# A gated cross-attention and SwiGLU block on one core: two loads of residual tiles go from SyncE's queue to ScalarE's, and GpSimd's bias additions and layernorm roots are interleaved by tile

## The chip, the cores and the metric

The kernel runs on one core of a Trainium2 chip. The metric is device time in microseconds (us) of one execution. Five engines work side by side, each with its own instruction queue that is carried out in order: TensorE (PE; its weight loads are shown as PEld), VectorE (DVE), ScalarE (ACT), GpSimd (POOL) and SyncE (SP), which here issues DMAs and computes nothing. They signal each other by semaphores: an instruction that waits for one holds back everything behind it on its engine.

## What is computed

```python
# x (8, 512, 512), ctx (8, 77, 512), mask (8, 1, 512, 77); 16 heads of 32; hidden 1536
x = x + tanh(g_xattn[0]) * attention(layernorm(x), ctx, ctx, mask)   # q, k, v, o projections with biases
x = x + tanh(g_ffn[0]) * swiglu(layernorm(x))                        # down(silu(gate(x)) * up(x))

def layernorm(x):
    return (x - mean(x)) / sqrt(var(x) + 1e-5)
```

The weights of the SwiGLU are integers times 1/127.

## The kernel before

The eight batches run one after another, 512 tokens each, as four tiles (t = 0 to 3) of 128 tokens by 512 features. Products are kept accurate by splitting each float32 operand into a high and a low float16 part; the high part is written by ScalarE, the low part by VectorE, and so a projection is two or three matmuls per 128 features.

A first stretch scales and splits the weights, computes keys and values and does the attention of batch 0. Then a loop runs over b = 1 to 6, and the last batch (b = 7) and its SwiGLU follow written out. One pass b has 16 slots. In slots 0 to 11 TensorE does gate and up chunk s of the SwiGLU of batch b-1 (12 hidden chunks of 128) between the scores and weighted sums of the attention of batch b; in slots 12 to 15 it does the down projection of batch b-1, one tile per slot. After the slots come `project(b)`, the output projection of the attention, tile by tile, and `front(b+1)`, the query projection of the next batch (four chunks, from the transposed first layernorm of batch b+1) with its first scores. The next pass starts with gate chunk 0 of batch b, which needs the whole second layernorm of batch b, transposed.

So at the end of pass b these steps follow each other for each tile t, all through the buffer x1, which holds the residual stream:

- VectorE adds the down projection of batch b-1 to x1 (`output_tile`, L987), SyncE stores the tile (`store`, L387), and when the store has landed the tile of x of the next batch is loaded into the same place (`load_residual`, L391, on semaphore `res_loaded[t]`).
- GpSimd adds the output bias to it (`residual`, L546).
- VectorE adds the projected attention (`residual_tile`, L912) and takes mean and variance (L882, L889).
- GpSimd computes 1/sqrt(var + eps) (`layernorm_scale2`, an add at L511 and a power at L514).
- VectorE normalises (`apply_layernorm2`, L899), ScalarE writes the high part (`high_layernorm`, L633), VectorE the low part (`low_layernorm`, L905), and SyncE issues the DMA transpose of the tile (`turn_layernorm`, L365), four of which TensorE waits for.

What sets the order is the order in which each engine's queue is written. VectorE goes: residual tile 0, residual tile 1, normalise 0, residual tile 2, normalise 1, low 0, residual tile 3, normalise 2, low 1, normalise 3, low 2, low 3. GpSimd goes: bias of tiles 0 to 3, then the roots of tiles 0 to 3. ScalarE goes: the high parts of the first layernorm of batch b+1 (slot 15), the high parts of the second layernorm of batch b, and the copies of the query chunks out of PSUM (`copy_q`, L643). SyncE goes, from slot 13: store 0, store 1, load 0, store 2, load 1, the four transposes of the first layernorm of batch b+1, load 2, store 3, load 3, the four transposes of the second layernorm of batch b. In pass 0 and in the last one the residual tiles come by one load long before.

Of the kernel before, what the change touches and what calls it, by code (L numbers as in the profile page):

```python
# [20 lines left out]
ALU = mybir.AluOpType  # L21
# [7 lines left out]
B, S, D = 8, 512, 512  # L29
# [4 lines left out]
TT = S // P  # L34
# [48 lines left out]
def attention_block(nc, x, ctx_t, mask, g_xattn, g_ffn, wq, bq, wk, bk, wv, bv, wo, bo,  # L83
                    wg_t, wu_t, wd_t, k_all, v_rows, out):
    x_v = x.rearrange("b (t p) d -> b p t d", p=P)
# [3 lines left out]
    with ExitStack() as ctx:  # L89
# [39 lines left out]
        bo_sb = tiles_b[:, 10]  # L129
# [8 lines left out]
        half_neg = sb("half_neg", [P, TT], F32)  # L138
# [22 lines left out]
        x1 = sb("x1", [P, TT, D], F32)  # L161
# [6 lines left out]
        mv = sb("mv", [P, 2, TT, 2], F32)  # L168
        vare = sb("vare", [P, 2, TT], F32)
        rstd = sb("rstd", [P, 2, TT], F32)  # L170
        eps_sb = sb("eps_sb", [P, TT], F32)
# [130 lines left out]
        def stream(b):  # L302

            return xa if isinstance(b, int) and b == B - 1 else x1
# [16 lines left out]
        def _(sp):  # L321
# [65 lines left out]
                sp.dma_start(out_v[f, t], stream(f)[:, t, :]).then_inc(out_stored[t], 16)  # L387

            def load_residual(f, t):
                sp.wait_ge(out_stored[t], 16 * (f + 1))  # L390
                sp.dma_start(x1[:, t, :], x_v[f + 1, :, t, :]).then_inc(res_loaded[t], 16)  # L391

# [31 lines left out]
            def slots(b):  # L424
                for s in range(SLOTS):
                    for c in range(KD):
                        if s == score_slot(b)[c] + 4:
                            turn_probs(b, c, 0)
                        if s == score_slot(b)[c] + 5:
                            turn_probs(b, c, 1)  # L430
                    if s == 0:
                        load_values(b)
                        if not isinstance(b, int):
                            load_x(b + 1)
                        else:
                            sp.wait_ge(xn_lo_done[1], TT * (B - 1))
                            sp.dma_start(xa[:, :, :], x_v[B - 1]).then_inc(last_res_loaded, 16)
                    if s == 10 and not isinstance(b, int):
                        load_keys(b + 1)
                        load_mask(b + 1)  # L440
                    if s > G_SLOTS:
                        store(b - 1, s - G_SLOTS - 1)
                        if s > G_SLOTS + 1 and not isinstance(b, int):
                            load_residual(b - 1, s - G_SLOTS - 2)
                    if s == SLOTS - 1 and not isinstance(b, int):
                        turn_layernorm(0, b + 1)
                if not isinstance(b, int):
                    load_residual(b - 1, TT - 2)
                    store(b - 1, TT - 1)
                    load_residual(b - 1, TT - 1)  # L450
                    turn_layernorm(1, b)
                else:
                    turn_layernorm(1, b)
                    store(b - 1, TT - 1)
# [35 lines left out]
        def _(pool):  # L490
# [14 lines left out]
                wait(pool, xn_done[0], TT * i)  # L505
                pool.tensor_tensor(rstd[:, 0, :], vare[:, 0, :], half_neg[:, :], ALU.pow).then_inc(rstd_done[0], 1)

            def layernorm_scale2(i):
                for t in range(TT):
                    pool.wait_ge(mv_done[1], TT * i + t + 1)  # L510
                    pool.tensor_tensor(vare[:, 1, t:t + 1], mv[:, 1, t, 1:2], eps_sb[:, 0:1],  # L511
                                       ALU.add).then_inc(vare_done[1], 1)
                    pool.wait_ge(vare_done[1], TT * i + t + 1)
                    pool.tensor_tensor(rstd[:, 1, t:t + 1], vare[:, 1, t:t + 1], half_neg[:, 0:1],  # L514
                                       ALU.pow).then_inc(rstd_done[1], 1)

            def normalise(b, c, t):
                pool.wait_ge(rsum_done, KD * TT * b + TT * c + t + 1)
# [13 lines left out]
                pool.tensor_tensor(h_lo[:, m, :], hf[:, m % 2, :], h_hi[:, m, :],  # L532
                                   ALU.subtract).then_inc(h_lo_done, 1)

            def residual(b):

                if isinstance(b, int) and b == 0:
                    pool.wait_ge(bo_scaled, 1)
                for t in range(TT):
                    if isinstance(b, int) and b == 0:  # L540
                        pool.wait_ge(first_res_loaded, 16)
                    elif isinstance(b, int) and b == B - 1:
                        pool.wait_ge(last_res_loaded, 16)
                    else:
                        pool.wait_ge(res_loaded[t], 16 * b)
                    pool.tensor_tensor(stream(b)[:, t, :], stream(b)[:, t, :], bo_sb, ALU.add).then_inc(res_done, 1)  # L546

            def largest_of_all(n):

# [8 lines left out]
            def slots(b, swiglu):  # L558
                for s in range(SLOTS):
                    if swiglu and 1 <= s <= G_SLOTS:  # L560
                        if s == 1:

                            wait(pool, down_done, TT * (b - 1))
                        split_h(b - 1, s - 1)
                    for c in range(KD):
                        if s == score_slot(b)[c] + 3:
                            normalise(b, c, 0)
                            normalise(b, c, 1)
                        if s == score_slot(b)[c] + 4:
                            normalise(b, c, 2)  # L570
                            normalise(b, c, 3)
                    if not swiglu:
                        if s in V_STEPS:
                            low_values(V_STEPS[s])
                        for n, quarter in LARGEST_STEPS.get(s, []):
                            if n != WD or quarter == 3:
                                largest_of_all(n)
                        if s == max(V_STEPS) + 1:
                            pool.wait_ge(v_done, B)
                            pool.memset(wd_lo[:, :, :], 0.0).then_inc(lo_cleared, 1)  # L580
                        if s == SLOTS // 2 + 2:
                            pool.wait_ge(tgate_done, 1)
                            pool.wait_ge(bo_loaded, 16)
                            pool.tensor_scalar(bo_sb, bo_sb, tgate[:, 0:1], None, ALU.mult).then_inc(bo_scaled, 1)
                    if s == (G_SLOTS + 1 if swiglu else G_SLOTS - 1) and (not isinstance(b, int) or b < B - 1):
                        layernorm_scale1(b + 1)
                residual(b)
                layernorm_scale2(b)

            largest_of_all(WK)  # L590
            largest_of_all(CX)
# [22 lines left out]
        def _(act):  # L614
# [88 lines left out]
            def split_in_parts(n, quarter):  # L703
# [4 lines left out]
                cols = slice(HID * quarter, HID * (quarter + 1))  # L708
                split_weights(n, hi[:, :, :].rearrange("p k n -> p (k n)")[:, cols], src[:, cols], quarter == 3)

            def slots(b, swiglu):
                for s in range(SLOTS):
                    if s == TURN_SLOT[KD - 1] + 2:
                        high_attn(b, KD - 1)
                        if not isinstance(b, int) or b < B - 1:
                            high_layernorm(0, b + 1)
                    for c in range(KD):
                        if s == score_slot(b)[c] + 4:
                            high_probs(b, c, 0)
                        if s == score_slot(b)[c] + 5:  # L720
                            high_probs(b, c, 2)
                    if swiglu and 1 <= s <= G_SLOTS:
                        high_h(b - 1, s - 1)
                    for c in range(KD):
                        if s == score_slot(b)[c] + 2:
                            exps(b, c, 1)
                        if s == score_slot(b)[c] + 3:
                            exps(b, c, 3)
                    if swiglu and s < G_SLOTS:
                        tanh_gate(b - 1, s)  # L730
                    for c in range(KD - 1):
                        if s == TURN_SLOT[c] + 2:
                            high_attn(b, c)
                    for c in range(KD):
                        if s == score_slot(b)[c] + 1:
                            exps(b, c, 0)
                        if s == score_slot(b)[c] + 2:
                            exps(b, c, 2)
                        if s == score_slot(b)[c] + 4:
                            high_probs(b, c, 1)  # L740
                        if s == score_slot(b)[c] + 5:
                            high_probs(b, c, 3)
                    if not swiglu:
                        if s in V_STEPS:
                            high_values(V_STEPS[s])
                        for n, quarter in SPLIT_STEPS.get(s, []):
                            split_in_parts(n, quarter)
                if isinstance(b, int) and b == 0:
                    act.wait_ge(v_done, B)
                    for quarter in range(4):  # L750
                        split_in_parts(WD, quarter)
                high_layernorm(1, b)
# [680 lines left out]
```

## Time and profile before

| | before |
|---|---|
| median of 3 runs | 957.41 us (957.08 to 959.67) |
| the profiled execution | 952.32 us |
| its span | 950.5 us |
| TensorE busy (matmuls) | 812.3 us, 85% |
| VectorE busy | 583.6 us, 61% |
| ScalarE busy | 507.1 us, 53% |
| GpSimd busy | 326.9 us, 34% |
| granted clock of TensorE, mean | 0.926 |

The span runs from the first to the last instruction of the profiled execution; what lies around it makes up its own time. Busy shares are means over stretches with different limits. The granted clock is the share of full speed that TensorE was given: 1.00 is 2.4 GHz, and at the lower level, 1.2 GHz, a matmul takes twice as long. A row of a timeline is one instruction or several of the same kind in a row (x8): its start, how long it took, its engine and line, what it writes and reads, and in brackets how long the engine was idle before it and what ended that.

### The profile page before, as it was taken

To read this page: it belongs to the slowest core of one execution; us is meant where nothing else is said; L and a number is where in the kernel's file an instruction comes from. 1 tells how busy PE (TensorE), PEld (TensorE's weight loads), DVE (VectorE), ACT (ScalarE), POOL (GpSimd) and SP (SyncE) were. 2 spreads that over 40 slices of the span, in tenths; PEclk is the share of its full clock that TensorE was granted. 3 is DMA by queue.
4 is the path that set the end of the run, shared out by engine and by line. 5 is a ranking of instruction groups with operands and counts; after the bars stand their busy time and mean duration, and the time that the engine had idled before them with its cause. 6 is when DMAs were issued, how large, how long until landed. Compare 5 with 4: busy or idle time off the path is not lost.

```text
span 950.5 us, 13703 instructions
## 1 busy us (share of the span) xinstructions
PE 812.3 (85%) x3840; PEld 367.8 (39%) x3840; DVE 583.6 (61%) x1162; ACT 507.1 (53%) x1545; POOL 326.9 (34%) x367
## 2 busy tenths in 40 slices
PE   6585041389998999899999999899989998998898
PEld 4231010144443444344444444444434443443343
DVE  4762556567765686567566756775667665765231
ACT  1375273348923893379417941894179516961230
POOL 2043124314432444235333434343424432461130
PEclk9798575599998999989999999999989998999899
DMA  7492726342564345524643454445434553442101
GB/s 248 94 358 53 204 56 134 58 109 45 92 142 115 74 77 136 112 77 80 139 105 92 77 126 109 103 77 124 115 87 88 104 130 99 83 84 70 31 1 45
DMA packets 236439, 98.74 MB, mean 104 GB/s; under 512 B 213384, under 2 KB 219128, under 8 KB 236280
## 3 DMA queue, kind: packets, MB, share of 16 engines
q1 hardware_dynamic: 236264, 97.11, 43.5%
q10 hardware_dynamic: 144, 1.26, 0.3%
q8 instruction: 15, 0.25, 0.1%
q14 instruction: 16, 0.13, 0.0%
HBM read 36.46 MB, written 11.54 MB: 50 GB/s over the span
## 4 chain that ended last, share of the span: by engine, by line
PE 59%; DVE 12%; issue 10%; DMA 7%; POOL 5%; SPq 4%; ACT 2%; DVEq 0%; POOLq 0%; ACTq 0%
PE big L1170 40%; PE big L1323 14%; PE sc L1170 4%; SPq L365 3%; DVE xn L905 3%; DMA xt<-xn 2%; DMA x<-in_x 2%; DVE amax L792 2%; POOL x L546 2%; DVE stats L882 2%; DVE xa L894 1%; PE aux L1256 1%; DMA stage_a<-in_wg_t 1%; DMA xa<-in_x 1%; POOL rstd L514 1%
## 5 line engine op out<-in xcount | busy, mean ns | idle before, releaser
L532 POOL TENSOR_TENSOR stage_a<-stage_b,stage_a 128x512 f16<-128x512 f32 x96 | 111.1, 1157 | 301.7 <-ACT stage_a L684 301.7
L1170 PE MATMUL big<-xt,wg_hi 128*128 128x512 f16 x768 | 191.4, 395 | 15.2 <-DMA xt<-xn 12.9
L1170 PE MATMUL big<-xt,wu_hi 128*128 128x512 f16 x768 | 186.1, 386 | 0.5 <-issue 0.5
L651 ACT ACTIVATE prob<-prob,nmax 128x77 f32<-128x77 f32 x512 | 176.0, 349 | 5.1 <-DVE nmax L951 5.1
L1323 PE MATMUL big<-wd_hi,stage_a 128*128 128x512 f16 x768 | 169.5, 379 | 0.0
L972 DVE SCALAR_TENSOR_TENSOR stage_b<-stage_b,big 128x512 f32<-128x512 f32 x96 | 65.8, 685 | 114.8 <-ACT stage_b L677 114.8
L1170 PEld LDWEIGHTS big<-xt,wg_hi 128*128 128x128 f16 x768 | 76.4, 100 | 104.3 <-issue 28.1
L1170 PEld LDWEIGHTS big<-xt,wu_hi 128*128 128x128 f16 x768 | 75.4, 100 | 99.1 <-issue 15.7
L1323 PEld LDWEIGHTS big<-wd_hi,stage_a 128*128 128x128 f16 x768 | 74.1, 98 | 93.1 <-issue 5.5
L661 ACT ACTIVATE p<-prob 128x616 f16<-128x616 f32 x128 | 91.1, 715 | 34.7 <-POOL prob L520 31.4
L633 ACT ACTIVATE xn<-xa 128x512 f16<-128x512 f32 x60 | 35.2, 625 | 129.1 <-DVE xa L899 125.7
L520 POOL TENSOR_TENSOR prob<-prob,rsums 128x308 f32<-128x308 f32 x128 | 93.8, 752 | 23.8 <-issue 14.6
L651 ACT ACTIVATION_READ_ACCUMULATOR prob<-prob,nmax 128x1 f32 x512 | 97.9, 191 | 0.0
L1170 PE MATMUL sc<-k_blocks,qa_hi 128*128 128x308 f16 x256 | 54.8, 305 | 43.7 <-DVE prob L944 32.0
L684 ACT ACTIVATE stage_a<-stage_b 128x512 f16<-128x512 f32 x96 | 60.0, 625 | 49.8 <-DVE stage_b L981 49.8
L677 ACT ACTIVATE stage_b<-big,tanh_scale 128x512 f32<-128x512 f32 x96 | 64.8, 675 | 36.6 <-PE big L1170 36.6
L1170 PE MATMUL big<-xt,wq_hi 128*128 128x512 f16 x256 | 77.2, 384 | 3.1 <-DMA xt<-xn 3.1
L546 POOL TENSOR_TENSOR x<-x,stage_b 128x512 f32<-128x512 f32 x28 | 38.3, 1372 | 118.1 <-DMA x<-in_x 118.1
L960 DVE SCALAR_TENSOR_TENSOR p<-prob,p 128x308 f16<-128x308 f32 x128 | 68.8, 544 | 15.4 <-ACT p L661 15.4
L981 DVE SCALAR_TENSOR_TENSOR stage_b<-stage_b,big 128x512 f32<-128x512 f32 x96 | 65.8, 686 | 16.7 <-PE big L1170 10.8
L944 DVE SCALAR_TENSOR_TENSOR prob<-sc,score_scale,cap 128x308 f32<-128x308 f32 x128 | 62.5, 529 | 0.8 <-PE sc L1170 0.2
L671 ACT ACTIVATE qa_hi<-aux 128x512 f16<-128x512 f32 x32 | 18.9, 592 | 77.9 <-PE aux L1256 77.9
(124 smaller groups left out, 989.5 us busy)
## 6 DMA issues: line engine op xcount, KB each, us to landing
xa<-in_x SPq DMA_DIRECT2D x9, 1024.0 KB, 5.0
out<-x SPq DMA_DIRECT2D x28, 256.0 KB, 2.3
x<-in_x SPq DMA_DIRECT2D x24, 256.0 KB, 2.7
stage_a<-in_wg_t SPq DMA_DIRECT2D x1, 3072.0 KB, 12.0
stage_b<-in_wu_t SPq DMA_DIRECT2D x1, 3072.0 KB, 22.5
stage_a<-in_wd_t SPq DMA_DIRECT2D x1, 3072.0 KB, 11.4
wd_lo<-in_ctx_t SPq DMA_DIRECT2D x2, 616.0 KB, 7.3
cap<-in_mask SPq DMA_DIRECT2D x8, 154.0 KB, 2.2
```

What stands on the lines that cost most here:

```text
L520: pool.tensor_tensor(p3, p3, rsums[:, c % 2, t, :].unsqueeze(2).to_broadcast((P, HPC, CT)), ALU.mult).then_inc(prob_done, 1)
L532: pool.tensor_tensor(h_lo[:, m, :], hf[:, m % 2, :], h_hi[:, m, :], ALU.subtract).then_inc(h_lo_done, 1)
L651: ins = act.activation(cols, cols, ACT.Exp, bias=nmax[:, c % 2, t, j:j + 1], accum_out=psums[:, c % 2, t, j:j + 1])
L661: act.activation(high, p3.unsqueeze(2).to_broadcast((P, HPC, 2, CT)), ACT.Identity, scale=P_TOP).then_inc(p_hi_done, 1)
L677: act.activation(th[:, m % 2, :], gate_bank[m][:, :], ACT.Tanh, scale=tanh_scale[:, 0:1]).then_inc(tanh_done, 1)
L684: act.activation(h_hi[:, m, :], hf[:, m % 2, :], ACT.Identity).then_inc(h_hi_done, 1)
L944: ins = dve.scalar_tensor_tensor(prob[:, c % 2, t, :].rearrange("p (h s) -> p h s", h=HPC), sc[:, t % 2, 0:KEYS].rearrange("p (h s) -> p h ...
L960: dve.scalar_tensor_tensor(p16[:, t, :, CT:2 * CT], prob[:, c % 2, t, :].rearrange("p (h s) -> p h s", h=HPC), P_TOP, p16[:, t, :, 0:CT], ...
L972: dve.scalar_tensor_tensor(gt[:, m % 2, :], th[:, m % 2, :], 1.0, gate_bank[m][:, :], ALU.add, ALU.mult).then_inc(gt_done, 1)
L981: dve.scalar_tensor_tensor(hf[:, m % 2, :], gt[:, m % 2, :], h_unscale, up_bank[m][:, :], ALU.mult, ALU.mult).then_inc(hf_done, 1)
L1170: mm = pe.matmul(bank, lhs, rhs, start=(n == 0), stop=(n == len(pairs) - 1))
L1323: mm = pe.matmul(down_bank[t][:, :], lhs, rhs, start=(m == 0 and n == 0), stop=(m == MH - 1 and n == len(pairs) - 1))
```

## The change

Three things are edited. SyncE no longer issues loads 2 and 3 of the residual; ScalarE does, in slot 15, behind the high parts of the first layernorm of batch b+1 and ahead of those of the second layernorm of batch b. With each load goes its wait for the store of the same tile. GpSimd's bias additions and roots become functions of one tile and go in another order, in every pass.

```diff
@@ SyncE, end of slots(b)
                 if not isinstance(b, int):
-                    load_residual(b - 1, TT - 2)
                     store(b - 1, TT - 1)
-                    load_residual(b - 1, TT - 1)
                     turn_layernorm(1, b)
@@ GpSimd, end of slots(b)
-                residual(b)
-                layernorm_scale2(b)
+                for t in range(TT - 1):
+                    residual(b, t)
+                layernorm_scale2(b, 0)
+                layernorm_scale2(b, 1)
+                residual(b, TT - 1)
+                layernorm_scale2(b, 2)
+                layernorm_scale2(b, 3)
@@ ScalarE
+            def load_residual(f, t):
+                act.wait_ge(out_stored[t], 16 * (f + 1))
+                act.dma_start(x1[:, t, :], x_v[f + 1, :, t, :]).then_inc(res_loaded[t], 16)
+
             def slots(b, swiglu):
                 for s in range(SLOTS):
                     if s == TURN_SLOT[KD - 1] + 2:
                         high_attn(b, KD - 1)
                         if not isinstance(b, int) or b < B - 1:
                             high_layernorm(0, b + 1)
+                        if not isinstance(b, int):
+                            load_residual(b - 1, TT - 2)
+                            load_residual(b - 1, TT - 1)
```

SyncE's queue at the end of a pass, before, from the last transpose of the first layernorm (L365, the first one shown) on; L391 is a load of a residual tile, L387 a store, and ISA and REGISTER_ALU rows are waits and address arithmetic:

```order
L363 REGISTER_ALU
L365 DMA_TRANSPOSE xt<-xn 128x8x128
L391 ISA
L391 DMA x<-in_x 128x512
L386 REGISTER_ALU
L387 ISA
L387 DMA out<-x 128x512
L391 ISA
L391 DMA x<-in_x 128x512
L317 REGISTER_ALU
L365 DMA_TRANSPOSE xt<-xn 128x8x128 x3
```

The same place of SyncE's queue with the change:

```order
L363 REGISTER_ALU
L365 DMA_TRANSPOSE xt<-xn 128x8x128
L386 REGISTER_ALU
L387 ISA
L387 DMA out<-x 128x512
L317 REGISTER_ALU
L365 DMA_TRANSPOSE xt<-xn 128x8x128 x3
```

The store of tile 3 now follows the transposes directly, and nothing stands between it and the transposes of the second layernorm.

ScalarE's queue at the end of a pass with the change, from the last high part of the first layernorm to the first query copies; L713 is the new load, the L633 row with x4 the high parts of the second layernorm. Before, the four L713 rows were not there:

```order
L633 ACTIVATE xn<-xa 128x512
L713 ISA
L713 DMA x<-in_x 128x512
L713 ISA
L713 DMA x<-in_x 128x512
L628 ISA
L633 ACTIVATE xn<-xa 128x512 x4
L643 ACTIVATE pt<-big,bqs,q_scale 128x512
L643 ACTIVATE qa_hi<-big,bqs,q_scale 128x512
```

The two loads, each with its wait, moved in ahead of the second layernorm's high parts and the query copies.

GpSimd's queue at the end of a pass, before: the roots of the first layernorm, the four bias additions, and the first of the four pairs of the second layernorm:

```order
L506 TENSOR_TENSOR rstd<-vare,half_neg 128x4
L546 TENSOR_TENSOR x<-x,stage_b 128x512 x4
L510 ISA
L511 TENSOR_TENSOR vare<-mv,eps_sb 128x1
L514 TENSOR_TENSOR rstd<-vare,half_neg 128x1
L510 REGISTER_ALU
```

And with the change (L541 is the bias addition, L509 and L512 the pair of a root):

```order
L505 TENSOR_TENSOR rstd<-vare,half_neg 128x4
L541 TENSOR_TENSOR x<-x,stage_b 128x512 x3
L508 ISA
L509 TENSOR_TENSOR vare<-mv,eps_sb 128x1
L512 TENSOR_TENSOR rstd<-vare,half_neg 128x1
L508 REGISTER_ALU
L509 TENSOR_TENSOR vare<-mv,eps_sb 128x1
L512 TENSOR_TENSOR rstd<-vare,half_neg 128x1
L541 TENSOR_TENSOR x<-x,stage_b 128x512
L508 REGISTER_ALU
L509 TENSOR_TENSOR vare<-mv,eps_sb 128x1
```

The fourth addition moved behind the roots of tiles 0 and 1.

## Rows read from the trace of the kernel before

**Rows 1.** Windows, gate chunk 1 to gate chunk 1: length, busy by engine, clock, DMA, GB/s

```profile
312.58:411.02 98.44, 94.78 (x466) 42.92 (x464) 65.52 (x136) 58.44 (x188) 36.96 (x42) 0.97 0.46 102
411.02:507.73 96.71, 93.68 (x467) 42.61 (x464) 65.59 (x136) 58.45 (x188) 36.91 (x42) 0.98 0.47 103
507.73:603.31 95.58, 92.10 (x466) 42.25 (x464) 65.47 (x136) 58.28 (x187) 36.90 (x42) 1.00 0.47 103
603.31:701.37 98.06, 94.74 (x467) 42.81 (x464) 65.67 (x136) 58.72 (x190) 36.79 (x42) 0.97 0.46 103
701.37:799.96 98.59, 94.95 (x466) 42.90 (x464) 65.39 (x136) 58.45 (x188) 37.05 (x42) 0.97 0.46 102
```

**Rows 2.** Timeline of TensorE, end of pass 1: first and last query matmuls, scores, gate

```profile
290.90 0.59 PE L1170 MATMUL big<-xt,wq_hi 128*128 128x512 f16 x2
...
301.04 0.38 PE L1170 MATMUL big<-xt,wq_lo 128*128 128x512 f16 x1
303.71 0.69 PE L1170 MATMUL sc<-k_blocks,qa_hi 128*128 128x308 f16 x2 [2.29 <-DVE qa_lo L860]
...
306.20 3.57 PE L1170 MATMUL big<-xt,wg_hi 128*128 128x512 f16 x8 [0.78 <-DMA xt<-xn]
...
312.58 1.89 PE L1170 MATMUL big<-xt,wg_hi 128*128 128x512 f16 x8
```

**Rows 3.** Timeline of TensorE, end of pass 4: last query matmul, gate, second scores, gate

```profile
594.27 0.38 PE L1170 MATMUL big<-xt,wq_lo 128*128 128x512 f16 x1
...
599.08 1.89 PE L1170 MATMUL big<-xt,wg_hi 128*128 128x512 f16 x8 [1.57 <-DMA xt<-xn]
...
602.53 0.43 PE L1170 MATMUL sc<-k_blocks,qa_hi 128*128 128x308 f16 x2
...
603.31 1.89 PE L1170 MATMUL big<-xt,wg_hi 128*128 128x512 f16 x8
```

**Rows 4.** Timeline of SyncE's DMA issues, end of pass 1

```profile
275.82 0.34 SPq L387 DMA_DIRECT2D out<-x  x1
...
279.45 6.17 SPq L365 DMA_TRANSPOSE xt<-xn  x4
285.82 0.42 SPq L391 DMA_DIRECT2D x<-in_x  x1
286.50 0.36 SPq L387 DMA_DIRECT2D out<-x  x1
289.44 0.34 SPq L391 DMA_DIRECT2D x<-in_x  x1
```

**Rows 5.** Timeline of GpSimd, end of pass 1: bias additions of tiles 2 and 3

```profile
288.73 1.26 POOL L546 TENSOR_TENSOR x<-x,stage_b 128x512 f32<-128x512 f32 x1 [7.65 <-DMA x<-in_x]
291.86 1.26 POOL L546 TENSOR_TENSOR x<-x,stage_b 128x512 f32<-128x512 f32 x1 [1.87 <-DMA x<-in_x]
```

**Rows 6.** Timeline of VectorE, end of pass 1: residual tile 0, normalise 0, residual tile 3

```profile
283.33 0.75 DVE L912 SCALAR_TENSOR_TENSOR x<-big,proj_scale,x 128x512 f32<-128x512 f32 x1 [0.43 <-PE big L1170]
...
293.94 0.55 DVE L899 TENSOR_SCALAR xa<-x,mv,rstd 128x512 f32<-128x512 f32 x1 [6.32 <-POOL rstd L514]
...
297.04 0.74 DVE L912 SCALAR_TENSOR_TENSOR x<-big,proj_scale,x 128x512 f32<-128x512 f32 x1
```

**Rows 7.** Timeline of ScalarE, end of pass 1: first high part of the second layernorm

```profile
294.60 0.63 ACT L633 ACTIVATE xn<-xa 128x512 f16<-128x512 f32 x1 [16.19 <-DVE xa L899]
```

**Rows 8.** Line L546, the bias additions: ns min/median/max, first and last start, forms

```profile
L546 POOL TENSOR_TENSOR x<-x,stage_b x28: 1261/1269/1732, 171.9 to 778.4; 128x512 f32<-128x512 f32 x28
```

**Rows 9.** Line L365, the transposes of the layernorms, all 64

```profile
DMA to landing us min/median/max: 3.0/3.3/4.1
```

**Rows 10.** Line L758, ScalarE's one DMA (queue part): ns min/median/max, start

```profile
L758 ACTq DMA_DIRECT2D k_all<-wu_lo x1: 392/392/392, 51.7 to 51.7; - x1
```

**Rows 11.** Timelines of GpSimd and VectorE, last pass: root 1, residual tile 3

```profile
869.95 0.55 POOL L514 TENSOR_TENSOR rstd<-vare,half_neg 128x1 f32<-128x1 f32 x1
...
872.93 0.74 DVE L912 SCALAR_TENSOR_TENSOR xa<-big,proj_scale,xa 128x512 f32<-128x512 f32 x1
```

More of the change, by code:

```diff
@@ L506, in layernorm_scale1, with layernorm_scale2 @@
                 pool.tensor_tensor(rstd[:, 0, :], vare[:, 0, :], half_neg[:, :], ALU.pow).then_inc(rstd_done[0], 1)
[L508 to L515, printed above, removed]
+            def layernorm_scale2(i, t):
+                pool.wait_ge(mv_done[1], TT * i + t + 1)
+                pool.tensor_tensor(vare[:, 1, t:t + 1], mv[:, 1, t, 1:2], eps_sb[:, 0:1],
+                                   ALU.add).then_inc(vare_done[1], 1)
+                pool.wait_ge(vare_done[1], TT * i + t + 1)
+                pool.tensor_tensor(rstd[:, 1, t:t + 1], vare[:, 1, t:t + 1], half_neg[:, 0:1],
+                                   ALU.pow).then_inc(rstd_done[1], 1)
             def normalise(b, c, t):
@@ L533, in split_h, with residual @@
                                    ALU.subtract).then_inc(h_lo_done, 1)
-            def residual(b):
+            def residual(b, t):
                 if isinstance(b, int) and b == 0:
                     pool.wait_ge(bo_scaled, 1)
[L539 to L546, printed above, removed]
+                    pool.wait_ge(first_res_loaded, 16)
+                elif isinstance(b, int) and b == B - 1:
+                    pool.wait_ge(last_res_loaded, 16)
+                else:
+                    pool.wait_ge(res_loaded[t], 16 * b)
+                pool.tensor_tensor(stream(b)[:, t, :], stream(b)[:, t, :], bo_sb, ALU.add).then_inc(res_done, 1)
             def largest_of_all(n):
```

## The prediction

> **What bounds the kernel now.** I read the busy shares first (TensorE 812.3 of 950.5 us, no other engine above 62%), then cut the loop at the same TensorE matmul of every pass, the start of gate chunk 1, and read the five periods [rows 1]. They are 98.44, 96.71, 95.58, 98.06 and 98.59 us while VectorE, ScalarE and GpSimd are busy 65, 58 and 37 us in each: TensorE sets the pace. The third period has a granted clock of 1.00, the others 0.97 or 0.98.
>
> Where TensorE loses time is one place, the seam between two passes: from the last matmul of the query projection of batch b+1 to gate chunk 1 of batch b. In pass 1 the last query matmul starts at 301.04, the first scores at 303.71 (2.29 us idle, for qa_lo), gate chunk 0 at 306.20 (0.78 idle, for the transposed xn), gate chunk 1 at 312.58 [rows 2]: 11.54 us. In pass 4 the same stretch is 594.27 to 603.31, 9.04 us, and there the clock did not fall: gate and up of chunk 0 take 599.08 to 602.53, 3.45 us, and one pair of score tiles 602.53 to 603.31, 0.78 us [rows 3]. Without waits the seam would be 0.22 (one matmul slot; 290.90 to 301.04 holds 47 of them [rows 2]) + 0.78 + 3.45 + 0.78 = 5.23 us. So pass 1 loses 6.31 us and pass 4 loses 3.81. Pass 4's period less its loss is 95.58 - 3.81 = 91.77; the other periods less 91.77 give the losses of passes 2, 3, 5 and 6: 6.67, 4.94, 6.29 and 6.82 [rows 1]. The sum over the six passes that the change touches is **34.8 us**. Pass 1 and pass 4 differ by the clock: TensorE idles about as long in both, but in pass 1 the chunk-0 stretch takes 306.20 to 312.58, 6.38 us against 4.23 [rows 2, 3], so a fall to the lower level (1.2 instead of 2.4 GHz) costs 2.15 us there. That the shortest seam is followed by the shortest period also says that time saved at the seam is kept.
>
> Why TensorE waits: follow the queues back. SyncE issues the four transposes of the first layernorm of batch b+1 (from 279.45, 6.17 us), and only then the load of residual tile 2 (285.82), though its tile was stored from 275.82; then store 3 (286.50), and when that has landed, load 3 (289.44) [rows 4]. GpSimd adds the bias to tile 2 at 288.73 and to tile 3 at 291.86, idle 7.65 and 1.87 us before them for the loads [rows 5]; the roots of the second layernorm stand behind all four additions. So VectorE, which had started on tile 0 at 283.33, sits 6.32 us until 293.94 for the first root, and then does everything in a row; tile 3's residual starts at 297.04, 13.71 after tile 0's (283.33) [rows 6]. ScalarE idles 16.19 us before its first high part of the second layernorm (294.60) [rows 7], and its copies of the queries stand behind the fourth. Gate chunk 0 starts 306.20 - 297.04 = 9.16 us after VectorE took up residual tile 3, the first scores 6.67 after it [rows 2, 6].
>
> **The change, part by part.** *Loads 2 and 3 on ScalarE.* SyncE loses two issues per pass. ScalarE reaches load 2 at 294.60 - 16.19 = 278.41 [rows 7], when tile 2's store is about down: it went out at 275.82, and store 3 took at most 289.44 - 286.50 = 2.94 us to land, so 278.8 is the latest. Load 2 goes out some 7 us earlier than at 285.82 [rows 4] and, at the 2.9 us it took then to GpSimd's start [rows 5], lands near 281.7. Store 3 moves up into load 2's old slot, 0.68 us earlier. Load 3 waits on ScalarE for that store and goes at about 288.8 to 289.4 instead of 289.44, landing 0 to 0.7 us sooner; I take 0.4, since load 2 now shares the engines with the transposes. An issue on ScalarE took 0.39 us (the one there is [rows 10]); two of them and the wait lie in its 16.19 idle us, so they cost nothing as long as store 3 lands before the first normalised tile is of use on VectorE (about 290). If that cover were gone, each microsecond of it would delay tile 3's load as well.
>
> *Roots between the additions.* Roots 0 and 1 now wait only for load 2 and for VectorE's moments, of which those of tile 1 end at 293.94 - 6.32 = 287.62 [rows 6]. VectorE can then normalise tile 0, take residual 2 when its projection is there (283.33 plus 24 matmul slots of 0.216, 288.5) and normalise tile 1, all before load 3 is there. Tile 3's residual starts when GpSimd has added the bias to it: 291.86 - 0.4 + 1.27 + 0.05 = 292.8 instead of 297.04. GpSimd's addition takes 1.26 to 1.73 us beside a busy VectorE [rows 8], so 292.8 to 293.2. From there the order is the old one (normalise 2, low 1, normalise 3, low 2, low 3, transposes), so I move the old distances: scores could start at 292.8 + 6.67 = 299.5, gate chunk 0 at 292.8 + 9.16 = 302.0. TensorE itself is at the scores at 301.26 and at the gate at 302.04. **Both waits of TensorE are just covered**, in pass 1 by nothing to spare; without the 0.4 us gate chunk 0 is 0.4 us late.
>
> *The first layernorm's transposes* now run beside load 2. The last of the four is issued by 279.45 + 6.17 = 285.62 and lands at most 4.1 us later [rows 4, 9], 289.7; TensorE wants it at 290.90 [rows 2]. Load 2 is 256 KB, 2.4 to 2.9 us from issue to use [rows 4, 5], and it moves from behind the transposes to in front of them, so 1.2 us of delay are covered at least; beyond that each microsecond costs one per seam.
>
> *First and last pass.* They load nothing on ScalarE, and GpSimd's fourth addition moves behind root 1. In the last pass root 1 ends at 870.50; the addition ends by 872.23 at its slowest, and VectorE takes tile 3 at 872.93 [rows 8, 11]: no cost, bounds 0 and 0.3 us.
>
> *The sum.* 34.8 us of losses go, less about 0.2 us left at each of six seams for the tie between the last transpose and TensorE: **33.6 us**. The profiled execution took 952.32 us (span 950.5 and 1.8 around it), so 918.7. The median of the runs shown is 957.41, 5.1 above it; the microseconds saved are the same ones, so 957.41 - 33.6 = 923.8.
>
> **One rule against it.** SyncE's queue held load 2 back from about 278.4 to 285.82, and one load's issue takes some 0.4 us [rows 4]. The Trainium skill, "DMA: Bandwidth & Descriptors", section "Issuing engines are not separate DMA queues", says that transfers started by SyncE, ScalarE or GpSimd end up on the same 16 engines and interleave, and that starting them from several saves only the time to start them. Taken alone that would leave the gain of the third rival below; but the time to start four transposes is here part of the wait, so the trace and the rule agree as far as the engines go, and the sum rests on the order.
>
> **The rivals.** (1) *A wait remains at the seam.* Load 3, the longer additions, or transposes in a crowded DMA leave TensorE idle. Nothing speaks for a large one, but the cover is thin. With 1 us at each seam and no fall of the clock the gain is 34.8 - 6 = 28.8: 928.6; with 1.5 us and a fall of 2.15 us each it is 34.8 - 21.9 = 12.9: 944.5.
>
> (2) *ScalarE is held: slower.* ScalarE now stands on the landing of store 3, with all high parts and query copies behind it. If load 2 and the transposes stretch each other, store 3 slips, and load 3 after it. Load 3 to gate chunk 0 is 1.27 + 0.05 + 9.16 = 10.5 us, so gate chunk 0 passes its old 306.20 once load 3 lands after 295.7, 3.9 us later than now. From there every microsecond is 6 us: a slip of 5 us gives 957.4 + 6 x 1.1 = 964. For it: the DMA engines are nearly full while the transposes run. Against it: the same bytes move in the same stretch today, in another order.
>
> (3) *Only issue time is saved.* Tile 3 stays the last link, and what was done ahead of it does not shorten the rest: 0.68 us per seam [rows 4], 4.1 us, 953.3. Against it: VectorE's 3.1 us between 293.94 and 297.04 [rows 6] are work that moves into its 6.32 idle us.
>
> **How the numbers follow.** Forecast 0.78, with 923.8 and, by the bounds (0 to 0.7 us for load 3, 1.27 to 1.73 for the addition), 922.6 (nothing left at the seams) to 928 (gate chunk 0 late by 0.4 + 0.46 us at each). Rival 1 0.10, rival 2 0.07, rival 3 0.05. About 0.3% is what a measurement of this kernel can tell from no change. Faster: 0.78 + 0.10 and a small part of rival 3, 0.90; same 0.03; slower 0.07. The range reaches from just below the full 34.8 us, 921, to rival 1's milder half, 936.
>
> **What would show it.** In the changed profile: periods near 92 us with clock 1.00; ScalarE issuing load 2 before 280 in pass 1, roots 0 and 1 ahead of the fourth addition; VectorE's wait for the first root gone, and in its place a shorter one for tile 3; gate chunk 0 at full speed right behind the scores. I am wrong if TensorE still waits over 1 us for the transposed xn at most seams, if chunk 0 still runs at the lower clock, or if TensorE now stops later in the pass, where VectorE and ScalarE get up to 7 us less per period.

## The result and the profile after

| | before | after |
|---|---|---|
| median of the runs, us | 957.25 (951.45 to 959.67, 4 runs) | 917.88 (917.38 to 919.72, 4 runs) |
| the profiled execution, us | 952.32 | 918.17 |
| its span, us | 950.5 | 916.4 |

The ratio is 0.9609 with a 95% interval of 0.9572 to 0.9646: 39.4 us less in the medians. The forecast was 923.8 with a range of 921 to 936, so the time lies below the range. Between the two profiled executions the difference is 34.2 us, where 33.6 had been worked out.

From the page of the changed kernel (busy us and share of the span; busy tenths and granted clock in 40 slices; the chain that ended last):

```profile
span 916.4 us, 13708 instructions
...
PE 797.5 (87%) x3840; PEld 365.6 (40%) x3840; DVE 585.0 (64%) x1162; ACT 508.2 (55%) x1545; POOL 328.4 (36%) x367
...
PE   6486141098999999999999999999999999998998
...
PEclk9797675589999999999999999999999999999999
...
PE 78%; DVE 6%; issue 6%; DMA 4%; POOL 2%; ACT 2%; SPq 1%; DVEq 0%; POOLq 0%; ACTq 0%
```

The other engines have the busy time they had, within 1.5 us. TensorE has 15 us less, most of it matmuls that no longer run at the lower clock, and from the eleventh slice on it is neither idle nor slowed until the last pass. The windows that answer to [rows 1], gate chunk 1 to gate chunk 1 (length, busy time by engine, clock, DMA share, GB/s):

```profile
308.43:400.20 91.77, 91.77 (x467) 42.35 (x464) 67.09 (x136) 58.71 (x189) 37.38 (x42) 1.00 0.49 109
400.20:491.97 91.77, 91.77 (x466) 42.37 (x464) 67.06 (x136) 58.66 (x189) 37.05 (x42) 1.00 0.49 109
...
675.52:767.29 91.77, 91.77 (x466) 42.40 (x464) 65.22 (x136) 58.70 (x189) 37.29 (x42) 1.00 0.50 109
```

Each period is 91.77 us, the length that remained before when a seam's loss was taken off, and TensorE is busy all of it. The seam of pass 1, which answers to [rows 2], in TensorE's timeline:

```profile
303.19 0.38 PE L1177 MATMUL big<-xt,wq_lo 128*128 128x512 f16 x1
303.40 0.42 PE L1177 MATMUL sc<-k_blocks,qa_hi 128*128 128x308 f16 x2
...
304.19 1.89 PE L1177 MATMUL big<-xt,wg_hi 128*128 128x512 f16 x8
305.91 1.89 PE L1177 MATMUL big<-xt,wu_hi 128*128 128x512 f16 x8
...
308.43 1.89 PE L1177 MATMUL big<-xt,wg_hi 128*128 128x512 f16 x8
```

From 303.19 to 308.43 are 5.24 us, with no idle time, where it was 11.54. How it came about, in the timelines of SyncE, ScalarE, GpSimd and VectorE at the end of the same pass (answering to [rows 4 to 7]):

```profile
281.53 6.31 SPq L365 DMA_TRANSPOSE xt<-xn  x4
288.10 0.41 SPq L387 DMA_DIRECT2D out<-x  x1
293.48 8.21 SPq L365 DMA_TRANSPOSE xt<-xn  x4
...
280.84 10.00 ACTq L713 DMA_DIRECT2D x<-in_x  x2
290.96 0.63 ACT L633 ACTIVATE xn<-xa 128x512 f16<-128x512 f32 x1 [10.40 <-DMA out<-x]
...
285.39 1.26 POOL L541 TENSOR_TENSOR x<-x,stage_b 128x512 f32<-128x512 f32 x1 [2.23 <-DMA x<-in_x]
287.25 0.19 POOL L509 TENSOR_TENSOR vare<-mv,eps_sb 128x1 f32<-128x1 f32 x1 [0.59 <-DVE mv L896]
...
293.22 1.29 POOL L541 TENSOR_TENSOR x<-x,stage_b 128x512 f32<-128x512 f32 x1 [2.35 <-DMA x<-in_x]
...
285.47 0.75 DVE L919 SCALAR_TENSOR_TENSOR x<-big,proj_scale,x 128x512 f32<-128x512 f32 x1 [0.50 <-PE big L1177]
...
289.68 0.52 DVE L906 TENSOR_SCALAR xa<-x,mv,rstd 128x512 f32<-128x512 f32 x1
...
294.62 0.75 DVE L919 SCALAR_TENSOR_TENSOR x<-big,proj_scale,x 128x512 f32<-128x512 f32 x1 [1.23 <-POOL x L541]
```

ScalarE issues load 2 at 280.84, ahead of the transposes, and load 3 9.7 us later, once store 3 is down. GpSimd computes root 0 as soon as VectorE has tile 0's moments (287.25), and VectorE normalises tile 0 without a wait (289.68, where [rows 6] show 6.32 us). Tile 3 is taken up 294.62 - 285.47 = 9.15 us after tile 0; it was 13.71, and 9.45 had been worked out.

### The profile page after: what moved, and what is told of

It is laid out like the page before. It is cut to its first block, busy times and chain, and to the rows that moved or that the text cites. A ratio compares the mean times of both kernels' runs of the same rounds, so it can differ in the third digit from the quotient of the medians.

```text
span 916.4 us, 13708 instructions
## 1 busy us (share of the span) xinstructions
PE 797.5 (87%) x3840; PEld 365.6 (40%) x3840; DVE 585.0 (64%) x1162; ACT 508.2 (55%) x1545; POOL 328.4 (36%) x367
## 3 DMA queue, kind: packets, MB, share of 16 engines
q10 hardware_dynamic: 1872, 4.41, 1.5%
HBM read 36.46 MB, written 11.54 MB: 52 GB/s over the span
## 4 chain that ended last, share of the span: by engine, by line
PE 78%; DVE 6%; issue 6%; DMA 4%; POOL 2%; ACT 2%; SPq 1%; DVEq 0%; POOLq 0%; ACTq 0%
PE big L1177 54%; PE big L1330 18%; PE sc L1177 5%; PE aux L1263 2%; DVE amax L799 2%; DMA xa<-in_x 1%; DMA stage_a<-in_wg_t 1%; ACT prob L651 1%; SPq L365 1%; DVE stats L889 1%; POOL wg_lo L600 1%; POOL wu_lo L601 1%; DVE amax_q L1009 1%; DVE xa L901 0%; DVE p L967 0%
## 5 line engine op out<-in xcount | busy, mean ns | idle before, releaser
L1177 PE MATMUL big<-xt,wg_hi 128*128 128x512 f16 x768 | 182.9, 381 | 6.0 <-DMA xt<-xn 3.9
L1177 PE MATMUL big<-xt,wu_hi 128*128 128x512 f16 x768 | 181.7, 379 | 1.4 <-issue 1.4
L633 ACT ACTIVATE xn<-xa 128x512 f16<-128x512 f32 x60 | 35.2, 625 | 104.0 <-DVE xa L906 89.3
L677 ACT ACTIVATE stage_b<-big,tanh_scale 128x512 f32<-128x512 f32 x96 | 64.9, 676 | 23.5 <-PE big L1177 23.3
L967 DVE SCALAR_TENSOR_TENSOR p<-prob,p 128x308 f16<-128x308 f32 x128 | 65.8, 521 | 14.9 <-ACT p L661 14.9
L541 POOL TENSOR_TENSOR x<-x,stage_b 128x512 f32<-128x512 f32 x28 | 41.3, 1478 | 78.1 <-DMA x<-in_x 78.1
```

Source lines behind the costliest of these rows:

```text
L677: act.activation(th[:, m % 2, :], gate_bank[m][:, :], ACT.Tanh, scale=tanh_scale[:, 0:1]).then_inc(tanh_done, 1)
L967: dve.scalar_tensor_tensor(p16[:, t, :, CT:2 * CT], prob[:, c % 2, t, :].rearrange("p (h s) -> p h s", h=HPC), P_TOP, p16[:, t, :, 0:CT], ...
L1177: mm = pe.matmul(bank, lhs, rhs, start=(n == 0), stop=(n == len(pairs) - 1))
```

## The experiments

What had to be explained is the 5 us by which the medians moved more than the profiled executions. In the following, the loss of a seam is its length less 5.23 us, read as in [rows 2, 3].

**The kernel before, profiled again.** No edit.

> The kernel before, unchanged, profiled once more. The question is why the runs of before had a median of 957.3 us while the execution I worked from took 952.32. Theory (seams vary): everything but the six seams takes the same time in every execution, 91.77 us per pass, and what varies is how long the seams run at the lower clock; so this execution's periods less 91.77, summed over six seams, exceed 34.8 us by just what its own time exceeds 952.3. Rival (the chip or the profiling): a longer or shorter execution shows in other stretches too, in the first stage or in the passes at 91.77.

> The kernel before, unchanged, profiled a third time, to have another draw of the seams. Theory (only the seams vary, by the clock, and the first stage by 1 to 3 us): periods less seam losses are 91.77 us again, and the six losses sum to anything between 25 and 41 us, with the time following them. Rival: an execution of another length with the same losses.

> The kernel before, unchanged: one more draw of its seams, in search of an execution near 957 us. Theory (time = 916.5 to 919.5 us + the losses at six seams): whatever its time, time less losses falls into that range; at 957 the six losses sum to about 39 us, six and a half each, the clock down at every seam. Rival: a long execution with losses of 33 to 36 us, its excess elsewhere.

> As the fourth draw: time less the six losses between 916.5 and 919.5 us.

> As the fourth draw: time less the six losses between 916.5 and 919.5 us.

> As the fourth draw: time less the six losses between 916.5 and 919.5 us.

The seven profiled executions of the kernel before, the first being the one of the rows above:

| execution | time, us | losses of the six seams, us | time less losses, us |
|---|---|---|---|
| first | 952.32 | 34.9 | 917.5 |
| second | 952.23 | 32.8 | 919.4 |
| third | 953.89 | 36.0 | 917.9 |
| fourth | 945.38 | 28.3 | 917.1 |
| fifth | 953.86 | 36.7 | 917.2 |
| sixth | 947.62 | 30.0 | 917.6 |
| seventh | 953.78 | 36.0 | 917.8 |

All periods less their seam's loss are 91.76 or 91.77 us, in every one. The time less the losses falls into 917.1 to 919.4; the changed kernel itself has 915.5 to 919.7 in its ten runs. So an execution of the kernel before is the changed kernel plus what its seams lost in it, to about 2 us; the second one, with the time of the first and 2.1 us less of losses, shows that the rest varies by as much, and there the first expectation missed. The losses differ from one execution to the next, but not equally at all seams: six of the seven lose 17.7 to 18.6 us at their first three seams together and differ in the last three, where they lose 11.8 to 18.5; the fourth lost 15.8 and 12.5. What decides at which seams the clock falls stays open. The fourth execution shows such a difference between two seams, in TensorE's timeline at the seams of passes 2 and 3:

```profile
401.26 0.43 PE L1170 MATMUL sc<-k_blocks,qa_hi 128*128 128x308 f16 x2 [1.83 <-DVE qa_lo L860]
...
403.73 1.89 PE L1170 MATMUL big<-xt,wg_hi 128*128 128x512 f16 x8 [1.51 <-DMA xt<-xn]
405.45 1.89 PE L1170 MATMUL big<-xt,wu_hi 128*128 128x512 f16 x8
...
496.83 0.43 PE L1170 MATMUL sc<-k_blocks,qa_hi 128*128 128x308 f16 x2 [1.96 <-DVE qa_lo L860]
...
499.33 3.57 PE L1170 MATMUL big<-xt,wg_hi 128*128 128x512 f16 x8 [1.54 <-DMA xt<-xn]
502.70 2.79 PE L1170 MATMUL big<-xt,wu_hi 128*128 128x512 f16 x8
```

The two idle stretches are the same within 0.13 us each; after the first pair the eight gate matmuls take 1.89 us, after the second 3.57. The losses are 3.7 and 6.4 us. The windows of that execution say the same by the granted clock, period by period:

```profile
312.51:407.96 95.45, 92.11 (x466) 42.22 (x464) 65.38 (x136) 58.23 (x187) 36.53 (x42) 1.00 0.47 103
407.96:506.12 98.16, 94.66 (x467) 42.88 (x465) 65.54 (x136) 58.80 (x191) 36.98 (x42) 0.97 0.47 103
506.12:602.85 96.73, 93.51 (x466) 42.57 (x464) 65.42 (x136) 58.47 (x188) 37.17 (x42) 0.98 0.47 103
602.85:698.31 95.46, 92.11 (x466) 42.22 (x464) 65.36 (x136) 58.26 (x187) 36.90 (x42) 1.00 0.47 104
698.31:793.92 95.61, 92.11 (x466) 42.31 (x464) 65.48 (x136) 58.67 (x189) 37.00 (x42) 1.00 0.48 105
```

Runs without a profile keep only the mean clock, and it goes the same way: of seven runs beside the second execution the three at 0.923 took 955.6 to 955.8 us, those at 0.926 to 0.930 took 950.2 to 950.7, the one at 0.933 took 947.1. No profiled execution was as long as the median of 957, and the clock of the runs that were is not on record; six seams of 6.5 us would make it, and single seams of up to 6.9 were seen. That the 5 us lay at the seams of those runs is therefore inferred from the other runs.

**The clock held at the seams of the kernel before.**

```diff
                 for c in range(KD):
                     query_chunk(b, c)
+                if not isinstance(b, int):
+                    spare(7)
                 scores(b, 0, 0)
+                if not isinstance(b, int):
+                    spare(6)
+            def spare(n):
+                for _ in range(n):
+                    pe.matmul(aux[:, :], wq_hi[:, 0, 0:P], wo_hi[:, 0, :], start=True, stop=True)
```

> The kernel before with 13 spare matmuls of 512 columns per seam (7 ahead of the first scores, 6 ahead of gate chunk 0, into a bank that is free there; their result is not used), so that TensorE is busy while it waits. Theory (seams vary, by the clock): the waits stay, 3.8 us a seam as in pass 4, the clock stays up, so 917.9 + 6 x 3.8 = 941 us, and the runs agree within 2 us instead of 8. Rival (the 5 us between the profiled execution and the median have nothing to do with the clock at the seams): 945 to 947, with the spread of before.

Measured: 939.91 us (937.88 to 940.38, 4 runs) beside 950.71 (947.13 to 955.80, 7 runs), ratio 0.9862 (0.9807 to 0.9917). TensorE at the seam of pass 1:

```profile
301.20 1.67 PE L1231 MATMUL aux<-wo_hi,wq_hi 128*128 128x512 f16 x7
303.58 0.43 PE L1170 MATMUL sc<-k_blocks,qa_hi 128*128 128x308 f16 x2 [0.71 <-DVE qa_lo L860]
...
304.37 1.46 PE L1231 MATMUL aux<-wo_hi,wq_hi 128*128 128x512 f16 x6
306.15 1.89 PE L1170 MATMUL big<-xt,wg_hi 128*128 128x512 f16 x8 [0.32 <-DMA xt<-xn]
```

The waits are as long as before, gate chunk 0 runs at full speed, the six losses are 3.6 to 4.2 us each (23.3 together) and the runs agree within 2.5 us. So about 23 us of the change's gain are waits, and the rest, 5 to 13 us in the seven profiled executions (28.3 to 36.7 less 23.3), is the clock. The Trainium skill, "TensorE: Matmul & The Clock Gate", section "Part 1: The HAM clock gate", calls the throttled state the default and activity what releases it; the spare matmuls, whose result nobody reads, agree with that: with them gate chunk 1 starts 4.2 us after gate chunk 0 at all six seams, as at full speed, and in the kernel before up to 7.1 us after it [rows 2, 3 show 6.38 and 4.23].

**Each part of the change alone.** Both diffs are against the changed kernel, and the second one shows its main lines only. First the loads on ScalarE with GpSimd's old order:

```diff
-                for t in range(TT - 1):
+                for t in range(TT):
                     residual(b, t)
-                layernorm_scale2(b, 0)
-                layernorm_scale2(b, 1)
-                residual(b, TT - 1)
-                layernorm_scale2(b, 2)
-                layernorm_scale2(b, 3)
+                for t in range(TT):
+                    layernorm_scale2(b, t)
```

> Only the first part of the change: ScalarE issues loads 2 and 3, GpSimd keeps the four additions ahead of all roots. Theory (the order counts): the first root still waits for load 3, which lands 0 to 0.7 us earlier, so VectorE starts the second layernorm about 0.4 us earlier per pass: 2 to 5 us below before, 950 to 955 us in the median, and the wait of about 6 us for the first root stays. Rival (the queue counts): with load 2 out early most of the gain is there: about 925 us.

Measured: 938.26 us (936.67 to 940.94), ratio 0.9860 (0.9804 to 0.9916): neither theory's number. The wait for the first root stayed (5.47 us in pass 1), but load 3 came earlier than I had it: in pass 2 GpSimd starts on tile 3 6.83 us after VectorE takes tile 0, where the kernel before has 389.70 - 381.40 = 8.30, so 1.47 us and not 0.4. Store 3 is issued 0.7 us sooner and load 3 follows it after 2.4 us instead of 3.1, now that no load goes out just ahead of the store; that this is why was not tested. TensorE's waits shrink with it and the clock falls at two of six seams only; pass 2 is one of them:

```profile
398.21 0.43 PE L1174 MATMUL sc<-k_blocks,qa_hi 128*128 128x308 f16 x2 [0.58 <-DVE qa_lo L864]
...
400.69 3.49 PE L1174 MATMUL big<-xt,wg_hi 128*128 128x512 f16 x8 [1.52 <-DMA xt<-xn]
```

The six losses are 19.3 us in the profiled execution: 2.4 to 4.1 each.

Then the order alone, with SyncE keeping both loads:

```diff
                 if not isinstance(b, int):
+                    load_residual(b - 1, TT - 2)
                     store(b - 1, TT - 1)
+                    load_residual(b - 1, TT - 1)
                     turn_layernorm(1, b)
@@ ScalarE
-                        if not isinstance(b, int):
-                            load_residual(b - 1, TT - 2)
-                            load_residual(b - 1, TT - 1)
```

> Only the second part: SyncE keeps loads 2 and 3 behind the transposes, GpSimd does the roots of tiles 0 and 1 ahead of the fourth addition. Theory (the order counts): load 2 lands at about 288.7 in pass 1, so root 0 is ready at about 290.9 and VectorE takes tile 3 at about 294.2 instead of 297.0; the scores are no longer late, gate chunk 0 still by about 1.4 us. Loss per seam 1.4 us with the clock held, 3.5 us with a fall: 926 to 939 us. Rival (the queue counts): no more than a few us, 950 or above.

Measured: 922.45 us (920.47 to 922.94), ratio 0.9677 (0.9624 to 0.9731), below the 926 to 939 that were expected. Pass 1:

```profile
302.48 0.42 PE L1172 MATMUL sc<-k_blocks,qa_hi 128*128 128x308 f16 x2
...
304.77 1.89 PE L1172 MATMUL big<-xt,wg_hi 128*128 128x512 f16 x8 [1.34 <-DMA xt<-xn]
```

The scores are on time and the gate is 1.5 us late in pass 1, as worked out; in passes 2 to 6 it is 0.3 to 0.9 us late, and the clock never falls. The six losses are 4.5 us. The order is the larger part (28 us on that chip), the loads alone give 12, and the two overlap: the loads on top of the order bring the last 4.5.

**How thick the cover is.** The cover is how much later tile 3 could be without TensorE waiting for it. The changed kernel with four spare half-tile additions on GpSimd ahead of the fourth bias addition (main lines of the diff only):

```diff
                     pool.wait_ge(res_loaded[t], 16 * b)
+                    if t == TT - 1:
+                        for k in range(4):
+                            pool.wait_ge(spare_done, 4 * b + k - 3)
+                            pool.tensor_tensor(spare[:, :], bo_sb[:, 0:D // 2], bo_sb[:, 0:D // 2],
+                                               ALU.add).then_inc(spare_done, 1)
```

> The changed kernel with four spare additions of half a tile on GpSimd between the wait for load 3 and the fourth addition (about 0.7 us each, 2.8 us together; their result is not used). It measures how thick the cover at the seams is. Theory: VectorE takes tile 3 2.8 us later, 11.7 to 11.9 us after tile 0; 9.16 us later comes gate chunk 0, at 20.9 to 21.1 where TensorE is there at 18.71, so 2.2 to 2.4 us of loss per seam with the clock held, 13 to 14 us in all: 931 us; with a fall at each seam 944. The runs should scatter more than those of the changed kernel (2.3 us). Rival (the cover is thick, several us): 918 to 921 us and the old spread.

Measured: 931.99 us (928.93 to 932.38), beside 917.98 for the changed kernel. GpSimd, VectorE's tiles 0 and 3, and TensorE's gate chunk 0 in pass 1:

```profile
293.87 3.08 POOL L547 TENSOR_TENSOR spare<-stage_b 128x256 f32<-128x256 f32 x4 [1.98 <-DMA x<-in_x]
...
286.50 0.75 DVE L927 SCALAR_TENSOR_TENSOR x<-big,proj_scale,x 128x512 f32<-128x512 f32 x1 [0.53 <-PE big L1185]
...
298.28 0.75 DVE L927 SCALAR_TENSOR_TENSOR x<-big,proj_scale,x 128x512 f32<-128x512 f32 x1 [3.87 <-POOL x L549]
...
307.44 1.89 PE L1185 MATMUL big<-xt,wg_hi 128*128 128x512 f16 x8 [1.53 <-DMA xt<-xn]
```

Tile 3 is taken up 11.78 us after tile 0 and gate chunk 0 starts 307.44 - 298.28 = 9.16 us later, the distance that the kernel before has in pass 1. Of 3.08 us of delay 1.9 to 2.2 reach TensorE at each seam, so the cover is about 1 us in this execution. In the profiled execution of the changed kernel it is thinner: in pass 1 tile 3's 9.15 and the 9.16 from there make 18.31 us after tile 0, and TensorE is at gate chunk 0 at 304.19 - 285.47 = 18.72, so 0.4 us. The clock held at all six seams, and the four runs lie within 3.5 us, no wider than the six of the changed kernel (4.0), where more scatter had been expected.

**The last pass.** The changed kernel with 17 spare matmuls where TensorE waits for the last batch's normalised tiles, beside the changed kernel itself:

```diff
                 slots(B - 1, True, lo_parts)
+                for _ in range(17):
+                    pe.matmul(aux[:, :], wq_hi[:, 0, 0:P], wo_hi[:, 0, :], start=True, stop=True)
```

> The changed kernel with 17 spare matmuls of 512 columns ahead of the last batch's gate chunk 0 (into a bank that is free there; their result is not used). In the last pass TensorE idles 3.91 us there and then runs gate chunk 0 at the lower clock: 849.25 to 852.45, 3.20 us instead of 1.73. Theory: the wait stays, the clock stays up: 1.5 us less than the changed kernel run beside it. Rival (the fall comes from elsewhere or the spare matmuls delay the gate): no gain, or up to 1 us more.

> The changed kernel, unchanged, on the same chip as its neighbours. Theory (nothing is left at the seams to vary): runs within 3 us of each other, 916 to 920 us, on any chip, while the kernel before scatters over 8 us beside it. Rival (chips differ): a shift of the changed kernel by some us as well.

Measured: 914.52 us (912.92 to 914.95, 5 runs) against 917.98 (915.48 to 919.45, 6 runs), so 3.5 us less, with no overlap of the runs. The changed kernel's own runs lie 4.0 us apart, a little wider than the 3 us expected, and it had a ratio of 0.9638 (0.9604 to 0.9672) to the kernel before on that chip, which ran 946.92 to 956.07 in 11 runs. The gate of the last batch with the spare matmuls:

```profile
843.31 3.83 PE L1373 MATMUL aux<-wo_hi,wq_hi 128*128 128x512 f16 x17
847.45 1.89 PE L1177 MATMUL big<-xt,wg_hi 128*128 128x512 f16 x8 [0.31 <-DMA xt<-xn]
```

and without:

```profile
848.79 3.57 PE L1177 MATMUL big<-xt,wg_hi 128*128 128x512 f16 x8 [3.90 <-DMA xt<-xn]
852.15 3.14 PE L1177 MATMUL big<-xt,wu_hi 128*128 128x512 f16 x8
855.12 1.89 PE L1177 MATMUL big<-xt,wg_hi 128*128 128x512 f16 x8
```

Chunk 0 took 6.33 us there against 3.45, so 2.9 us come from the clock, more than the 1.5 of the execution I had sized it by. Some 1.6 us more differ at the seam out of pass 0, where the spare matmuls do not run. There the changed kernel shows two idle stretches for which the profile names no cause (issue):

```profile
210.55 1.89 PE L1177 MATMUL big<-xt,wg_hi 128*128 128x512 f16 x8 [2.16 <-issue]
...
214.12 1.46 PE L1177 MATMUL big<-xt,wu_hi 128*128 128x512 f16 x6 [1.26 <-issue]
```

With the spare matmuls the first is 1.93 us and the second is missing; why is open, and so it is open how much of the 3.5 us between the medians belongs to the clock. This version is faster than both kernels.

## Why the prediction was wrong, and where it was right

**The step that failed is the base.** It reads: "The median of the runs shown is 957.41, 5.1 above it; the microseconds saved are the same ones, so 957.41 - 33.6 = 923.8." The microseconds are not the same ones. The 5.1 us between the profiled execution and the median are themselves losses at the seams, by all that the seven executions show, and the change takes them away too. I had the facts for it: pass 4 kept its clock and pass 1 lost it, after about as much idle time [rows 2, 3], so the loss could differ from run to run. What is left when the seams are empty does not depend on that. The range hung on the same base, and so its lower end of 921 was too high as well. Had the sum been made as an end value, 952.32 - 34.8 = 917.5, it would have met the 917.88; the number of the text for the profiled execution, 918.7, met its 918.17. That it met it within 0.6 us is in part luck: the seams gave back 34.8 us and not 33.6, the first stage up to gate chunk 1 of pass 1 ended 216.65 - 214.51 = 2.1 us later, and what follows the sixth seam was 1.4 us shorter.

**The seams.** The forecast was that both waits go and the clock stays up, with 0.2 us left at each. Nothing is left: 0.01 us each. The time saved at the seam was kept to the end, as the constant 91.77 us had said.

**The loads.** Load 2 goes early, as forecast: 4.63 us before VectorE takes tile 0, where 283.33 - 278.8 = 4.5 had been worked out; that it is 280.84 and not before 280 comes from the later start of the pass. In pass 1 it took 4.5 us to GpSimd's addition, where I had 2.9; GpSimd adds to it at 285.39, 0.08 us before VectorE takes tile 0, and I had 1.6. It cost nothing, since root 0 was not due before 287.25. In passes 2 to 6, where the transposes start as close behind it, the load took 2.7 to 3.1 us, so the transposes by themselves do not make the 4.5. The mean busy share of the DMA engines was 0.87 in the stretch of pass 1 and 0.48 to 0.63 in the others. The Trainium skill, "DMA: Bandwidth & Descriptors", section "Issuing engines are not separate DMA queues", says that transfers started by different engines run on the same 16 DMA engines and interleave; the trace agrees as far as these shares go, and what else ran in pass 1 is open. What ScalarE's queue bought is the place in the order. Load 3 was mis-sized the other way: GpSimd's addition to it comes 0.78 us sooner in pass 1 (293.22 - 285.47 = 7.75 against 8.53) and 0.9 to 1.8 sooner in the later passes, not 0.4; that is what made the cover 0.4 us and more instead of nothing.

**The order of the roots.** Tile 3 is taken up at 9.15 after tile 0, against 9.45; the distances from there, 6.67 to the scores and 9.16 to the gate, held wherever TensorE waited (9.07 to 9.31 to the gate, over the kernel before, each part alone and the spare additions).

**The rivals.** No wait remained (rival 1; the spare additions show what it would have cost). ScalarE stood 10.40 us at store 3's landing and had its work done in time (rival 2). Rival 3 fell with the order alone, which gave most of the gain. In the last pass no cost shows: the wait at the last gate is 3.91 us, 4.41 before.

## What to carry to other kernels

When losses in a profile are waits that end with or without a fall of the clock, the profiled execution is one case of several: forecast the time that is left once they are gone, from that execution alone, and don't subtract its losses from a median of others. An in-order queue is read by what stands ahead of an instruction, not by how long it takes itself: a load of 0.4 us stood behind transposes of 6 us, the next one behind a store's landing, and four tiny roots behind an addition that waited for it. Where TensorE must wait a few microseconds, spare matmuls into a free bank can hold its clock, and show at once how much of a loss was the clock.

## What was not expected of the hardware

The same two idle stretches of TensorE (1.83 and 1.51 us, 1.96 and 1.54) were followed by full speed in one pass and by the lower clock in the next, in one execution. Waits of up to 0.4 and then 1.4 to 1.6 us (the spare additions) were not followed by a fall at any of six seams. Of the six seams with the loads alone, the clock fell after 0.58 and 1.52 us and after 0.60 and 1.68, and held after the longer 1.44 and 1.54. The losses of the six seams together ran from 28.3 to 36.7 us in seven executions, and eleven runs of the kernel before on one chip lay 9 us apart, while kernels whose clock held at all six seams stayed within 2 to 4.
